# P summed by VectorE, the first fold ahead of the Gram matrix, and a new order of loads and work in a language-model layer

**Profile.** How to read it: one execution, slowest core, us unless ns; L and a number is a source line. 1 busy time by engine, 2 the same in 40 slices (tenths; PEclk the granted TensorE clock), 3 DMA queues, 4 the chain that set the end, 5 groups by cost and what they waited for, 6 DMA issues and landing times.

```text
span 183.6 us, 3181 instructions; the slowest of 8 cores (182.1 to 184.4 us)
## 1 busy us (share of the span) xinstructions
PE 174.0 (95%) x1348; PEld 138.2 (75%) x1348; DVE 134.8 (73%) x185; ACT 86.2 (47%) x105; POOL 7.9 (4%) x18
## 2 busy tenths in 40 slices
PE   7998889998988899999999999999999999999994
PEld 2776668874467897878878787787878878787762
DVE  3447479999797999999999889598787953613113
ACT  3126797434034963756727725553561574111200
POOL 0510002000000100100001001000100000000000
PEclk9999999999999999999999999999999999999999
DMA  5868999991001353623803700800520000000003
GB/s 109 260 187 257 320 336 320 245 224 41 0 4 57 86 118 78 138 44 86 175 0 108 152 0 0 175 0 2 123 52 0 0 4 0 0 4 0 0 0 114
DMA packets 4831, 17.53 MB, mean 95 GB/s; under 512 B 693, under 2 KB 972, under 8 KB 4690
## 3 DMA queue, kind: packets, MB, share of 16 engines
q1 hardware_dynamic: 3456, 11.01, 20.1%
q0 software_dynamic: 1216, 6.33, 16.0%
q10 hardware_dynamic: 146, 0.00, 0.0%
HBM read 10.62 MB, written 0.52 MB: 61 GB/s over the span
## 4 chain that ended last, share of the span: by engine, by line
PE 72%; DVE 11%; DMA 7%; issue 4%; ACT 2%; SPq 2%; POOL 1%; POOLq 0%; DVEq 0%
PE ps L544 43%; PE ps L569 23%; DMA packed_sb<-packed 7%; PE ps L523 4%; PE ps L457 1%; POOL early L268 1%; DVE parts_sb L744 1%; ACT w L299 1%; SPq L227 1%; DVE codes L700 1%; DVE region L807 1%; DVE region L824 1%; DVE x2T L879 1%; DVE region L819 1%; DVE region L829 1%
## 5 line engine op out<-in xcount | busy, mean ns | idle before, releaser
L544 PE MATMUL ps<-x2T,w 128*128 128x256 f16 (+1 forms) x480 | 43.8, 251 | 1.6 <-ACT x2T L364 1.4
L544 PE MATMUL ps<-x2T,early 128*128 128x256 f16 x384 | 43.2, 273 | 0.0
L544 PEld LDWEIGHTS ps<-x2T,w 128*128 128x128 f16 x480 | 38.9, 98 | 5.6 <-ACT x2T L364 1.8
L544 PEld LDWEIGHTS ps<-x2T,early 128*128 128x128 f16 x384 | 37.6, 98 | 4.3
L886 DVE SCALAR_TENSOR_TENSOR region<-region,undo,ps 128x512 f32<-128x512 f32 x16 | 11.9, 745 | 23.2 <-PE ps L544 23.2
L382 ACT ACTIVATE region<-region 128x512 f16<-128x512 f32 x16 | 10.1, 631 | 34.6 <-DVE region L886 34.6
L299 ACT ACTIVATE w<-codes 128x2048 f16<-128x2048 fp8e4 x12 | 22.8, 1900 | 4.1 <-DVE codes L700 4.1
L299 ACT ACTIVATE early<-codes 128x2048 f16<-128x2048 fp8e4 x12 | 22.7, 1896 | 0.0
L569 PE MATMUL ps<-w,region 128*128 128x256 f16 (+1 forms) x144 | 22.1, 308 | 0.0
L569 PE MATMUL ps<-early,region 128*128 128x256 f16 (+1 forms) x144 | 21.8, 308 | 0.0
L480 PE MATMUL ps<-early 128*128 128x256 f32 x80 | 18.9, 382 | 2.3 <-DMA early<-w_in 2.3
(11 more groups left out here) (117 smaller groups left out, 128.4 us busy)
## 6 DMA issues: line engine op xcount, KB each, us to landing
scl<-parts_sb POOLq DMA_DIRECT2D x8, 768.0 KB, 5.5
early<-w_in SPq DMA_DIRECT2D x10, 512.0 KB, 11.5
packed_sb<-packed SPq DMA_DIRECT2D x8, 384.0 KB, 5.0
w_out_sb<-w_out SPq DMA_DIRECT2D x1, 1024.0 KB, 11.9
region<-all_scales SPq DMA_DIRECT2D x1, 768.0 KB, 7.3
early<-p_rows SPq DMA_DIRECT2D x1, 256.0 KB, 3.0
out<-h SPq DMA_DIRECT2D x1, 256.0 KB, 2.1
out<-h SPq DMA_DIRECT2D x2, 128.0 KB, 1.9
```

What stands on the lines that cost most here:

```text
L544: last = nc.tensor.matmul(ps[:, GATE_BANK + 2 * b + m, i * TOK + first:i * TOK + first + count], w[:, ws, m, 1 - kt // 2, at:at + P], x2T[ ...
```

**Old kernel.**

| | before |
|---|---|
| time, median of 3 runs | 185.77 us (185.74 to 208.44) |
| time of the profiled execution | 186.93 us |
| its span, first to last instruction, core 7 | 184.4 us |
| PE busy | 174.0 us (95%) |
| DVE busy | 134.8 us (73%) |
| ACT busy | 86.2 us (47%) |
| chain that ended last, by engine | PE 72%, DVE 11%, DMA 7%, issue 4%, ACT 2% |
| chain, feed-forward lines L544 and L569 | 43% and 23% |
| granted TensorE clock | full in all 40 slices |

**Task.**

```python
emb = E[token_ids]                                  # 32000 x 128 table
h = einsum('bse,me->bsm', emb, P)                   # P: 512 x 128
xn = layernorm(h)
q, k, v, a, g = split(xn @ w_in.T, 5)               # w_in: 2560 x 512, 16 heads of 32
q = q * rsqrt(mean(q * q) + eps); k = tanh(k); a = clip(sigmoid(a + 2), 0.6, 0.9995)
memory: chunked scan (chunks of 64) of states = prefix * (state + cumsum(k*v / max(prefix, 1e-6)))
y = sigmoid(g) * (q * memory) + (1 - sigmoid(g)) * v
h = h + y @ w_out.T                                 # w_out: 512 x 512
x2 = layernorm(h)
Wg, Wu, Wd = 4-bit codes through a table, times one scale for each block of 32
h = h + (gelu(x2 @ Wg.T) * (x2 @ Wu.T)) @ Wd.T      # hidden size 4096
```

**Change tried.** The mean of P over its rows was four products of a constant matrix with the four parts of P; now VectorE sums the four parts first and one product makes the mean. There are three fewer warm-up products ahead of it, P is turned after the mean as before, and the first fold stands ahead of the Gram matrix. The queue of SyncE asks for w_in pieces 0 to 3 and the first packed codes before it waits for the gathers, then the scales, and w_out comes after all ten pieces, where before it came after piece 4. The scales get a place of their own in memory (shared with h and the normalized second input, which come later), so the copy of v no longer waits for them. The instructions of TensorE, ScalarE and VectorE stand in new orders; the waits that guard a bank sit in the helpers. In ScalarE's order the conversion of the first group's down codes comes after the second layer norm of tile 0, and those of the second group's gate and up codes before the feed-forward loop. In VectorE's order the scaling of the first gate codes is ahead of the second tile's y. TensorE closes tile 0's projection first and turns its normalized input ahead of the last projection. The diff below leaves out moved bodies that do not change.

```diff
-WARM_FIRST, WARM_SECOND = 4, 3
+WARM_FIRST, WARM_SECOND = 4, 1
...
-        h = sb("h", [P, TT, D], F32)
+        late = sb("late", [P, 2 * TT * D], F32)
+        h = late[:, 0:TT * D].rearrange("p (t d) -> p t d", t=TT)
+        xn2 = late[:, TT * D:2 * TT * D].rearrange("p (t d) -> p t d", t=TT)
+
+        scales_sb = late[:, 0:MATS * GW].rearrange("p (m w) -> p m w", m=MATS)
         x2T = sb("x2T", [P, 2, KT, TOK], F16)
-        xn2 = sb("xn2", [P, TT, D], F32)
...
-        scales_sb = region[:, UNITS * W:UNITS * W + MATS * GW].rearrange("p (m w) -> p m w", m=MATS)
...
             sp.dma_start(flat(p_sb), p_rows).then_inc(p_in, 16)
             load_w_in(0)
+            load_w_in(1)
             load_packed(0)
-            load_w_in(1)
+            load_w_in(2)
+            load_w_in(3)
             sp.wait_ge(gathers_issued, 1)
-            load_w_in(2)
             sp.dma_start(flat(scales_sb), all_scales).then_inc(scales_in, 16)
-            load_w_in(3)
             load_w_in(4)
+            load_w_in(5)
+            load_w_in(6)
+            load_packed(1)
+            load_w_in(7)
+            load_w_in(8)
+            load_w_in(9)
             sp.dma_start(flat(w_out_sb), w_out).then_inc(w_out_in, 16)
-            load_packed(1)
-            for j in range(5, N_PIECES):
-                load_w_in(j)
             for g in range(2, GROUPS):
...
             act.dma_start(ids_sb[:, :], ids).then_inc(ids_in, 16)
             act.dma_start(last_row[:, :], table[VOCAB - 1:VOCAB, :]).then_inc(last_in, 16)
             act.wait_ge(ones_ready, 1)
             nc.scalar.activation(warm[:, 0:1], bias[:, 0:1], ACT.Sqrt)
-            act.wait_ge(last_spread, 1)
-            nc.scalar.activation(emb, ps[:, LAST_BANK, 0:P].unsqueeze(1).broadcast_to([P, TT, P]), ACT.Copy)\
-                .then_inc(last_copied, 1)
-            act.wait_ge(p_turned, 1)
-            nc.scalar.activation(pt_sb, ps[:, PT_BANK, :], ACT.Copy).then_inc(pt_copied, 1)
-            act.wait_ge(gram_made, 1)
-            nc.scalar.activation(gram[:, :], ps[:, GRAM_BANK, 0:P], ACT.Copy).then_inc(gram_copied, 1)
+            copy_last_row()
+            copy_gram()
+            copy_wc(0)
+            copy_pt()
+            copy_wc(1)
             copy_emb(0)
-            copy_wc(0)
             copy_emb(1)
             root_first(0)
             root_first(1)
-            copy_wc(1)
+            copy_wc(2)
+            convert(0, 0)
             copy_embs(0)
             copy_embs(1)
-            convert(0, 0)
-            copy_wc(2)
+            copy_wc(3)
+            copy_wc(4)
+            convert(0, 1)
             square_q(0)
-            convert(0, 1)
+            square_q(1)
             root_q(0)
-            square_q(1)
-            copy_wc(3)
-            act.wait_ge(s_up_ready, 1)
-            act.wait_ge(scales_in, 16)
-            for m in range(MATS):
-                nc.scalar.activation(parts_sb[:, 0, m, :], scales_sb[:, m, :], ACT.Copy, scale=s_up[:, m:m + 1])\
-                    .then_inc(scales_scaled, 1)
             root_q(1)
-            copy_wc(4)
             nc.scalar.activation(warm[:, 1:2], bias[:, 0:1], ACT.Sigmoid)
             decay(0)
             copy_wc(5)
+            scale_scales()
             decay(1)
-            convert(0, 2)
             copy_wc(6)
+            value(0)
             key(0)
-            value(0)
             copy_wc(7)
             key(1)
             value(1)
             copy_wc(8)
             copy_wc(9)
-            nc.scalar.activation(sg[:, 0, :], piece(0, G), ACT.Sigmoid).then_inc(g_sig, 1)
-            for t in range(TT):
-                last_gate(t)
+            first_gate()
+            last_gate(0)
+            last_gate(1)
             nc.scalar.activation(warm[:, 2:3], bias[:, 0:1], ACT.Sqrt)
             root_second(0)
             x2_high(0)
+            convert(0, 2)
+            root_second(1)
+            nc.scalar.activation(warm[:, 3:4], bias[:, 0:1], ACT.Gelu_apprx_tanh)
+            x2_high(1)
+            convert(1, 0)
+            convert(1, 1)
             copy_h(0)
-            root_second(1)
-            convert(1, 0)
-            x2_high(1)
             copy_h(1)
-            nc.scalar.activation(warm[:, 3:4], bias[:, 0:1], ACT.Gelu_apprx_tanh)
             for s in range(STEPS):
                 g = s // 2 + 1
                 ffn_gelu(s)
-                if s % 2 == 0 and g < GROUPS:
+                if s % 2 == 0 and 0 < s and g < GROUPS:
                     convert(g, 1)
                 ffn_high(s)
...
+            def make_mean():
+                pe.wait_ge(p_summed, 1)
+                nc.tensor.matmul(ps[:, MEAN_BANK, 0:P], mean[:, :], p_sum[:, :], start=True, stop=True)\
+                    .then_inc(mean_made, 1)
+
+            def turn_p():
+                pe.wait_ge(p_in, 16)
+                pe.wait_ge(ident_ready, 1)
+                for kt in range(KT):
+                    last = nc.tensor.transpose(ps[:, PT_BANK, kt * P:(kt + 1) * P], p_sb[:, kt, :], ident[:, :])
+                last.then_inc(p_turned, 1)
+
+            def make_gram():
+                pe.wait_ge(pc_ready, 1)
+                for kt in range(KT):
+                    last = nc.tensor.matmul(ps[:, GRAM_BANK, 0:P], pc[:, kt, :], pc[:, kt, :],
+                                            start=(kt == 0), stop=(kt == KT - 1))
+                last.then_inc(gram_made, 1)
...
+                if i == 0:
+                    pe.wait_ge(pc_ready, 1)
...
+            def free_bank(i):
+                u, section = PIECES[i - PIECE_BANKS]
+                used = {Q: q_normed, A: a_sig, K: k_tanh, V: v_copied, G: g_sig}[section]
+                pe.wait_ge(used, u + 1)
+
...
-            keep_warm(1)
-            pe.wait_ge(last_in, 16)
-            nc.tensor.matmul(ps[:, LAST_BANK, 0:P], ones[0:1, :], last_row[:, :], start=True, stop=True)\
-                .then_inc(last_spread, 1)
             keep_warm(WARM_SECOND)
-            pe.wait_ge(p_in, 16)
-            for kt in range(KT):
-                last = nc.tensor.matmul(ps[:, MEAN_BANK, 0:P], mean[:, :], p_sb[:, kt, :],
-                                        start=(kt == 0), stop=(kt == KT - 1))
-            last.then_inc(mean_made, 1)
-            pe.wait_ge(ident_ready, 1)
-            for kt in range(KT):
-                last = nc.tensor.transpose(ps[:, PT_BANK, kt * P:(kt + 1) * P], p_sb[:, kt, :], ident[:, :])
-            last.then_inc(p_turned, 1)
-            pe.wait_ge(pc_ready, 1)
-            for kt in range(KT):
-                last = nc.tensor.matmul(ps[:, GRAM_BANK, 0:P], pc[:, kt, :], pc[:, kt, :],
-                                        start=(kt == 0), stop=(kt == KT - 1))
-            last.then_inc(gram_made, 1)
+            spread_last_row()
+            make_mean()
+            turn_p()
             fold(0)
+            make_gram()
+            fold(1)
             turn_emb(0)
+            fold(2)
             turn_emb(1)
             make_z(0)
             make_z(1)
-            fold(1)
+            fold(3)
             turn_embs(0)
             turn_embs(1)
-            fold(2)
+            fold(4)
             make_q(0)
-            fold(3)
             make_q(1)
-            fold(4)
+            fold(5)
             make_piece(2)
-            pe.wait_ge(pt_copied, 1)
+            make_piece(3)
+            fold(6)
+            make_piece(4)
+            make_piece(5)
             turn_q(0)
-            make_piece(3)
-            fold(5)
-            pe.wait_ge(q_normed, 1)
-            make_piece(4)
-            fold(6)
-            pe.wait_ge(q_normed, 2)
-            make_piece(5)
             fold(7)
-            pe.wait_ge(a_sig, 1)
             make_piece(6)
+            make_piece(7)
             turn_q(1)
-            pe.wait_ge(a_sig, 2)
-            make_piece(7)
             fold(8)
             fold(9)
-            pe.wait_ge(k_tanh, 1)
             make_piece(8)
+            make_last_piece(0)
             open_sum(0)
-            pe.wait_ge(wc_copied, N_PIECES)
-            pe.wait_ge(v_copied, 1)
-            make_last_piece(0)
-            pe.wait_ge(k_tanh, 2)
             make_last_piece(1)
-            pe.wait_ge(w_out_in, 16)
-            pe.wait_ge(y_ready, 1)
             project(0, 0)
+            project(1, 0)
             open_sum(1)
-            pe.wait_ge(y_ready, 2)
-            project(1, 0).then_inc(attn_made, 1)
             project(0, 1)
-            pe.wait_ge(y_ready, 3)
-            project(1, 1).then_inc(attn_made, 1)
-
             turn_x2(0)
-            pe.wait_ge(x2_hi, 1)
-            pe.wait_ge(v_copied, UNITS)
-            for m in range(2):
-                pe.wait_ge(w_ready, m + 1)
-                for s in range(FIRST_STEPS):
-                    if m == 1 and s == 0:
-                        turn_x2(1)
-                    gate_up(s, 0, SEQ_LEN, m)
+            project(1, 1)
+            open_gates(0)
+            turn_x2(1)
+            open_gates(1)
```

(124 more changed lines are left out.)

**Outcome.** Slower: a run takes 1.2% more time than it did.

The changed kernel took 187.54, 188.10 and 188.41 us against 185.74 and 185.77 us of the kernel before: a ratio of 1.0122, 95% interval 1.0065 to 1.0178. It is slower, by about 2.3 us. In some executions of either kernel some of the cores ran at a lower clock throughout and the time was over 208 us; they are left out of every ratio, median and range in this document. The size of the loss rests on only two times of the kernel before: on the chip of the first four experiments, 18 of its executions took 185.94 to 187.59 us, with a median of 186.8.

The account below looks back on a forecast made before the run. TensorE, held up by its w_in weights, was taken to bound the stage up to the projection: 3.2 us of waits plus 2.2 us from P, 5.4 us, less 0.8, gain 4.6 us: 181.2 us, range 178.3 to 184.3.

Parts of the forecast that it names:

- the waits for w_in (1.44 and 1.79 us): TensorE's idle time ahead of folds 3 and 5; both waits were expected to go, 3.2 us.
- P is ready 2.2 us earlier: Centred P, ahead of the Gram matrix, ready at about 6.7 us through one product and fewer warm-up products: 2.2 us.
- TensorE's 5.4 us: On TensorE's path to the projection at 44.09 us: 3.2 us of w_in waits plus 2.2 us from P.
- 0.8 for VectorE and the gathers: Taken off the gain: VectorE limits the feed-forward start, and the gathers share DMA engines with two more pieces; 0.8 us.
- the load of the weights bounds the stage: Up to the projection, TensorE is held up by its weights, the waits running through w_in piece 5, there at 27.81 us.
- the new order of projection and turning: TensorE's new order at the projection: given nothing, its small gains counted against VectorE's and the gathers' 0.8 us.
- The way in which the time could end slower: Gathers queued beside four pieces land 4 to 5 us late; ScalarE or VectorE hold every fold behind them: about 187.5 us.

Follow-up runs that it names:

- the first four experiments: Changed kernel with 20 idle TensorE products (0.998), two ScalarE instructions moved (0.9888), or w_in pieces 2 and 3 behind gathers (1.0172); old kernel with new queue (1.0058).

**Why the prediction was wrong.**

I forecast 181.2 us, a gain of 4.6 us, and it was a loss of about 2.3 us. The gain did not come because y, which the projection waits for, came later and not earlier. The main cause of the loss is TensorE's clock. The change let TensorE get through the pieces 3.9 us earlier (the ninth was done at 37.65 us in place of 41.51), y was not there, TensorE stood idle for 3.2 us from 38.1 us on, and on five of eight cores the granted clock then was 0.50 for most of the projection: its first 8 recorded products took up to 6.49 us, against 3.67 on a core that kept its clock. Twenty products of zeros in TensorE's idle stretches ahead of the projection kept the clock at 0.999 or 1.000 on every core of the profiled execution and took the ratio from 1.0122 to 0.998. The Trainium skill ("TensorE: Matmul & The Clock Gate", Part 1: The HAM clock gate) says that an idle TensorE is put back to 1.2 GHz and that sustained work brings 2.4 GHz again. The trace agrees: TensorE was idle from 38.1 to 41.3 us on the slowest core, and its mean granted clock from 40 to 50 us was 0.52.

On the slowest cores (core 7 before, core 5 after) the miss adds up: I expected the projection 4.6 us earlier and it started 0.9 us later, 5.5 us; the clock cost 2.7 us; and the new order of the projection, which I had put at nothing, gave back 2.3 us. That is 5.9 us, the distance from the expected span (184.4 less 4.6 us) to the measured 185.7.

Point by point:

- **That the waits for w_in (1.44 and 1.79 us) go: right.** The changed kernel has none of them, and TensorE is busy all 10 us from 20 to 30 us.
- **That P is ready 2.2 us earlier: right in its size (2.4 us), wrong in its worth.** Centred P came at 6.51 us instead of 8.88. But fold 0, now run at once, took 3.52 us instead of 1.89, so fold 0 and the Gram matrix together ended 0.96 us earlier (10.97 against 11.93 us). Then fold 1 ran, TensorE waited 0.76 us for the gathered embedding rows, and the first row was turned at 13.46 us, later than the 11.77 us of before: nothing was left.
- **That TensorE's 5.4 us are the time's, less 0.8 for VectorE and the gathers: this is the step that failed.** On TensorE it came to 3.9 us. The projection doesn't wait for TensorE but for y, and y came later: the first projection started 0.9 us later on the slowest core (44.97 against 44.09) and 2.1 us later as a mean of the eight. Two things held y. With the new queue the first embedding rows were turned at 13.2 to 14.1 us instead of 11.5 to 12.4, and on every core y's last step began 30.6 to 30.8 us after that. And in ScalarE's new order a conversion stood ahead of the squares of q, and the table load and the decay ahead of the scaling of the block scales; moving the conversion and the scaling brought y 2.65 us nearer to the rows and the ratio to 0.9888. I had counted 0.8 us for VectorE and the gathers together, and nothing in the sum for ScalarE's order.
- **That the load of the weights bounds the stage: only half of it.** With the new queue alone in the old kernel the waits for w_in went and the ratio was 1.0058: a wait of 1.9 us for the rows came in their place. With ScalarE's order and the clock mended, and the rows no longer awaited (other rows, loaded plainly behind piece 1), TensorE waited up to 1.8 us for w_in instead, and the time was unchanged, 183.1 to 183.2 us against 183.17; those loads, which stood ahead of piece 2, were themselves a part of its lateness. When pieces 2 and 3 of the changed kernel stood behind the gathers, it waited 2.4 us for w_in, the projection began at 46.7 to 48.4 us instead of 44.7 to 45.6, and the ratio was 1.0172. The DMA engines are busy for 0.98 of the stretch from 10 to 20 us in the changed kernel, and each order that I tried moved the wait from one load to another.
- **That the new order of projection and turning is worth nothing: wrong, and it hid part of the loss.** At full clock the way from the first projection to tile 0's turned x2 fell from 7.8 us to 6.1 on every core, and the way to the end of the span from 140.3 us to 138.0 (the kernel before, and the changed kernel with the twenty idle products, both core 7).
- **The way in which the time could end slower, as I put it** (gathers 4 to 5 us late, ScalarE or VectorE holding the folds, 187.5 us), had the right parts in it but not their sizes. The rows were 1.9 us late as a mean, and TensorE was done with the ninth piece earlier, not later; the clock, which turned it into a loss, was not in it. That 187.5 us lies near the measured 188.1 is in part luck.

The account for the slowest cores (core 7 before, core 5 after): y 0.9 us later, 2.3 us gained behind it by the order of the projection, 2.7 us lost there to the clock (140.7 against 138.0): 1.3 us, as the spans say (184.4 and 185.7). The times moved by 2.3 us. The further 1 us isn't explained by one profiled execution of each kernel: the changed kernel's longest span was 185.7, 186.6 and 186.3 us in its three executions, with other cores losing the clock, and the two times of the kernel before, 185.74 and 185.77 us, were lower than that of its profiled execution, 186.93.

With both mended, ScalarE's two instructions moved and 8 idle products, the kernel took 183.17 us, 0.982 of before (0.969 to 0.995). Of the 4.6 us that I forecast some 3 were there to be had, with a wide interval; what holds the rest was not isolated.

**What to carry to other kernels.**

An engine that is made faster ahead of a join gains nothing unless the other side of the join moves too: before crediting the time of a removed wait, follow the other operand back, here y through VectorE and ScalarE to the rows. An idle stretch that this makes on TensorE isn't free: look at the granted clock behind it on every core, and fill it with idle products if the next work there is on the path. Where the transfers of a stage keep the DMA engines busy throughout (0.98 to 1.00 from 10 to 30 us here), putting one load forward puts another back, so ask for each load at what time its user first needs it.

**What the runs showed of the hardware.**

- The clock's fall is not the same on all cores. In one execution of the changed kernel, with a wait of 3.2 us on each core ahead of the product that opens the projection's sum, cores 0, 1, 2, 5 and 7 lost it for most of the projection, core 3 for about 2 us ahead of it (0.50 from 42 to 44 us), and cores 4 and 6 not at all. With ScalarE's two instructions moved, the wait ahead of the projection was 2.1 us on all eight cores, and the clock still fell to 0.50 on five of them.
- The granted clock in the profile reads 1.00 in the first 10 us, but TensorE wasn't at full rate there. Fold 0 of the changed kernel took 3.52 us and fold 1, the same work, 1.89 us; warm-up products of 512 columns were issued 0.43 us apart. The Trainium skill ("TensorE: Matmul & The Clock Gate", Wait — 56ns, not 53.3ns?) gives 426.7 ns for 512 columns at 1.2 GHz, and the trace's 0.43 us agrees. So at the start the durations tell more than the clock's row. Whether fewer warm-up products prolonged it was not tried.
- Two plain loads of 64 KB in rows of 512 bytes at the head of the queue went with a wait of 2.2 us for the 512 KB piece behind them, where without them there was no wait. At the 346 GB/s that the changed kernel's DMA engines reached from 20 to 30 us their 128 KB would take 0.4 us (an estimate). Why it was so much more was not isolated.
